# Shift rows of both token parities turned by one product of 48 columns

## The diff under test

The two products of 24 columns, one for each parity, become one product of 48 columns. The result has 48 rows of 125 instead of 24 rows of 250, and so have its copy and its store; the layout in DRAM stays the same. Side 1's turn moves behind the value products pv(3) of the same slot.

```diff
-        sh_rows = sb("sh_rows", [2 * 3 * PAIRS, SIDES, NT], BF16)
+        sh_rows = sb("sh_rows", [R * 2 * 3 * PAIRS, SIDES, P], BF16)
...
-                sp.dma_start(shift_parts[side].rearrange("m a g c -> (m a g) c"),
+                sp.dma_start(shift_parts[side].rearrange("m a g (r c) -> r (m a g) c", r=R),
                              sh_rows[:, side, :]).then_inc(shift_stored[side], 16)
...
+                    if slot == 2 and on("D"):
+                        pv(3, d, kd)
                     if slot == 2:
                         if on("C"):
                             wait(pe, sh_low[1], c + 1)
...
                             shift_turn(1)
-                    if slot == 2 and on("D"):
-                        pv(3, d, kd)
...
             def shift_turn(side):
 
-                for r in range(R):
-                    last = pe.matmul(m1[0:2 * 3 * PAIRS, r * P:(r + 1) * P],
-                                     sh_parts[:, side, r].rearrange("p m a g -> p (m a g)"), id16[0:P, 0:P],
-                                     start=True, stop=True)
-                last.then_inc(shT_ready[side], 1)
+                pe.matmul(m1[0:R * 2 * 3 * PAIRS, 0:P], sh_parts[:, side].rearrange("p r m a g -> p (r m a g)"), id16[0:P, 0:P],
+                          start=True, stop=True).then_inc(shT_ready[side], 1)
...
-                act.copy(sh_rows[:, side, :], m1[0:2 * 3 * PAIRS, 0:NT]).then_inc(shT_taken[side], 1)
+                act.copy(sh_rows[:, side, :], m1[0:R * 2 * 3 * PAIRS, 0:P]).then_inc(shT_taken[side], 1)
```

## The computation

```python
x_origin, x_emap, x_lbp = jnp.split(x, 3, axis=1)         # 250 tokens each
h = cross_attn(x_origin, x_emap) + cross_attn(x_origin, x_lbp)
#   cross_attn: layer norm; q from x_origin, k and v from the other side; 8 heads of 8;
#   softmax(q k^T / 8) v; output projection
h = h + attn(_layernorm(h))                                # one masked head of 64
h = h + ffn(_layernorm(h))                                 # one of 32 experts for each token
```

## Baseline

| | |
|---|---|
| time, median of 3 runs | 1427.03 us (1426.83 to 1427.27) |
| profiled execution | 1426.53 us |
| its span | 1424.7 us |
| TensorE busy | 1369.3 us, 96% |
| VectorE, ScalarE, GpSimd busy | 75%, 69%, 53% |
| mean share of DMA in use | 22.7% |
| the turns (L625) | 256 products, median 218 ns each |
| the copies (L672) | 128, median 341 ns each |

### One profiled run, no edit

How to read it: one execution, slowest core, us unless ns; L and a number is a source line. 1 busy time by engine, 2 the same in 40 slices (tenths; PEclk the granted TensorE clock), 3 DMA queues, 4 the chain that set the end, 5 groups by cost and what they waited for, 6 DMA issues and landing times.

```text
span 1424.7 us, 42213 instructions
## 1 busy us (share of the span) xinstructions
PE 1369.3 (96%) x14349; PEld 954.5 (67%) x14349; DVE 1069.9 (75%) x2394; ACT 976.1 (69%) x1796; POOL 760.0 (53%) x1796
## 2 busy tenths in 40 slices
PE   4999999999999999999999999999999999999996
PEld 2457667677677766767767676776776776677664
DVE  3677877877777787887787787788778778778742
ACT  1467676777777777777777777777777777777662
POOL 2455555555555555555555555555555555555331
PEclk9899999999999999999999999999999999999996
DMA  2222222222212212222221221221222222122100
GB/s 64 63 63 64 47 57 64 52 48 64 60 43 61 64 45 57 64 49 51 64 58 43 63 63 46 57 64 46 54 64 55 46 63 63 44 60 58 33 7 6
DMA packets 108042, 76.07 MB, mean 53 GB/s; under 512 B 56389, under 2 KB 107846, under 8 KB 108010
## 3 DMA queue, kind: packets, MB, share of 16 engines
q1 hardware_dynamic: 108010, 75.65, 22.7%
HBM read 51.52 MB, written 24.06 MB: 53 GB/s over the span
## 4 chain that ended last, share of the span: by engine, by line
PE 91%; issue 3%; DMA 2%; SPq 1%; DVE 1%; ACT 1%; POOL 1%; POOLq 0%; DVEq 0%; ACTq 0%
PE o_bank L415 17%; PE exp_bank L399 12%; PE m L641 9%; PE max_bank L384 8%; PE m L454 5%; PE m L587 4%; PE m L519 4%; PE m L424 4%; PE m L566 4%; PE m L509 4%; PE m L426 3%; PE m L554 3%; PE m L464 2%; PE m L494 2%; PE m L634 2%
## 5 line engine op out<-in xcount | busy, mean ns | idle before, releaser
L819 DVE TENSOR_REDUCE neg_max<-max_bank 125x4 f32<-125x1000 f32 x512 | 612.0, 1195 | 53.9 <-PE max_bank L384 43.1
L666 ACT ACTIVATE probs<-exp_bank 125x1000 f32<-125x1000 f32 x512 | 513.0, 1002 | 143.0 <-PE exp_bank L399 142.7
L415 PE MATMUL o_bank<-probs,v_aug 125*32 125x250 f32 x4096 | 273.4, 380 | 0.0
L399 PE MATMUL exp_bank<-q_stack,k_stack 51*125 51x250 bf16 (+1 forms) x2048 | 219.4, 293 | 6.4 <-issue 4.1
L384 PE MATMUL max_bank<-k_stack,q_stack 48*125 48x250 bf16 x2048 | 198.3, 271 | 5.9 <-DMA k_stack<-k_parts 4.2
L1011 POOL TENSOR_TENSOR st<-st,minus_half 125x2 f32<-125x2 f32 (+1 forms) x192 | 175.6, 915 | 15.1
L399 PEld LDWEIGHTS exp_bank<-q_stack,k_stack 51*125 51x125 bf16 (+1 forms) x2048 | 97.6, 131 | 102.5 <-issue 78.5
L415 PEld LDWEIGHTS o_bank<-probs,v_aug 125*32 125x32 f32 x4096 | 118.8, 110 | 66.3 <-issue 32.5
L1043 POOL TENSOR_TENSOR z_parts<-z_rest,z_parts 128x500 bf16<-128x500 f32 x64 | 68.4, 1068 | 168.8 <-DVE z_parts L853 168.8
L1025 POOL TENSOR_TENSOR sh_parts<-neg_max,one 125x16 bf16<-125x16 f32 x128 | 27.6, 216 | 227.7 <-DVE neg_max L819 225.7
L641 PE MATMUL m<-x_rows,w_sb 128*128 128x250 f32 x512 | 145.7, 408 | 1.5 <-ACT x_rows L730 0.8
(11 more groups left out here) (113 smaller groups left out, 2455.1 us busy)
## 6 DMA issues: line engine op xcount, KB each, us to landing
x_in<-x SPq DMA_DIRECT2D x64, 187.5 KB
k_parts<-z_parts SPq DMA_DIRECT2D x128, 93.8 KB, 3.0
k_stack<-k_parts SPq DMA_DIRECT2D x128, 93.8 KB
k_stack<-k_parts SPq DMA_DIRECT2D x128, 62.5 KB
q_parts<-z_parts SPq DMA_DIRECT2D x64, 93.8 KB, 2.4
q_stack<-q_parts SPq DMA_DIRECT2D x128, 46.9 KB
q_stack<-shift_parts SPq DMA_DIRECT2D x256, 5.9 KB
q_stack<-q_parts SPq DMA_DIRECT2D x128, 31.2 KB
```

Of the source, the lines that this page charges most:

```text
L399: last = pe.matmul(exp_bank[0:P, m, kt * NT:(kt + 1) * NT], k_stack[k][at:at + rows, side, pair, kt * P:(kt + 1) * P], q_stack[k][at:at + ...
L415: last = pe.matmul(o_bank[32 * j:32 * j + 32, side * NT:(side + 1) * NT], v_aug[k][:, side * R + kt, head, :], probs[:, head, kt, :], star ...
L666: act.activation(probs[:, head:head + 2].rearrange("p h k q -> p h (k q)"), exp_bank[0:P, :, 0:R * NT], ACT.Exp, scale=SCALE).then_inc(exp ...
L819: dve.tensor_reduce(neg_max[:, side].rearrange("p r (m g) -> p m r g", g=PAIRS)[:, :, :, pair], max_bank[0:P, :, 0:R * NT].rearrange("p m ...
```

## On the chip

Slower: a run takes 0.67% more time than it did.

The changed kernel is slower: 1436.91 us, median of 5 runs (1432.96 to 1442.54), beside 1427.27 us for the kernel before in the same comparison; the ratio is 1.0067, 95% interval 1.0040 to 1.0094. The medians of the kernel before differ a little between comparisons (1427.27, 1428.85, 1429.45 us), so ratios are taken inside a comparison only.

What follows compares the result with a forecast made beforehand. The prediction took TensorE as the bound and summed 0.05 to 0.07 us saved in each of 64 batches to 3 to 4.5 us; 1427.0 less 4 gave 1423 us, range 1417 to 1429.

Steps and rivals of the forecast that it cites:

- I expect no new wait.: Side 1's store starts later, but shift loads were issued by 719.41 for a slot 8 several us on: no new wait.
- One product less saves 0.05 us on side 0 and 0.02 on side 1.: Turn after pv(1), side 0: about 0.05 us saved, perhaps partly given back; after pv(3), side 1: 0.02 us, perhaps nothing.
- strongest way to the other side: At each turn, 48-column product shares no time with value products, costs about 0.05 us more than assumed: 1430 us; slower 0.16.
- TensorE bounds the kernel, so the sum is made of its starts.: Where the change acts, TensorE is busy for 96% of the span and the chain of waits lies on it for 91%.

## Looking back

### Why the prediction was wrong

The forecast was 1423 us, with 1417 to 1429 as the range; 1436.9 was measured, 0.67% over the kernel before.

**The main cause: the start.** The new form (one product of 48 columns, its copy and store of 48 rows, side 1's turn behind the value products) in the six start-up iterations lets TensorE's granted clock fall there, and that is most of the loss. The forecast multiplied one iteration from the middle by 64 and left the start out. In the profiled executions 6.9 of 9.8 us are lost before VectorE writes the first batch (133.05 us instead of 126.16). TensorE's granted clock is 0.66 between 50 and 60 us and 0.51 between 90 and 100, at its lower level for most of that, where the kernel before had 1.00. With the new form in the six start-up iterations alone the kernel took 0.49% more than the kernel before; with the old form there and the new one everywhere else, 0.13% more. The mean granted clock of all runs agrees: its median is 0.980 in the changed kernel, 0.984 to 0.985 before, and 0.985 again with the old form in the start-up.

**"I expect no new wait."** That step failed. The forecast checked the room in the middle of the run, where the shift rows have several microseconds, and no wait came there indeed. At the start the rows of side 0 are the last thing to arrive, and TensorE waited 0.81 and 0.69 us for them ahead of its scores; after each of these waits the clock fell. The forecast gave the store of 48 rows a later start and no price. It holds SyncE for 0.64 us instead of 0.30, and the loads behind it come later after its start, by 0.4 us for side 0 (2.30 instead of 1.90) and by 0.8 for side 1 (2.12 instead of 1.32). What sets off the falls stays open in part. Of the 1.22 us by which the rows came late ahead of the first wait, 0.84 arose before the store was issued. With the old products and only the store cut into two of shorter pieces, side 0's loads came as late (2.29 us), and that kernel took 0.10% more (-0.01 to 0.21%), so the store alone does not account for the loss. The later turn alone cost nothing that shows (ratio 1.0004). The new product, copy and store with the turn at its old place took 0.34% more (0.22 to 0.45%). Which of these parts, or which two together, lose the clock wasn't separated.

**One product less saves 0.05 us on side 0 and 0.02 on side 1.** Wrong in its sign. The 48-column product takes 0.165 to 0.169 us, where the pair of 24-column ones took 0.073 and 0.091 over the value products. The pair ran beside the value products: on side 0 it started 0.87 us after their start, while the 48-column product starts after 0.98, like the full-width ones. The forecast named this as its strongest way to the other side, but took it for the less likely one and priced such a turn at about 0.10 us, too little; both turns got dearer, by 0.09 and 0.08 us. A rule of the Trainium skill speaks for it (TensorEngine Tiling (Array Packing), Key Properties): a change of tiling mode drains TensorE. If the value products, 32 columns wide, run in tiles of that width, 24 columns fit such a tile and 48 don't; the starts at 0.87 and 0.98 us agree with it, though no run here shows the mode.

**TensorE bounds the kernel, so the sum is made of its starts.** Too coarse where the change acts. Of the 0.24 us that TensorE is late at the one-hot products behind side 0's turn, 0.03 are left at the projection behind them, because that projection waits for ScalarE's copy of the turned rows, which in the kernel before began only when ScalarE was through with its exponentials; the copy got 0.08 us shorter. So the iteration lengthens by only 0.025 us, 1.5 us in 57 iterations. By the same rows a cheaper turn on side 0 would have had to pass this copy before it saved anything; no run tried it.

**The end.** The last 1.4 us of the profiled difference are no sure effect. The changed kernel took 101.48 us there and the kernel before 100.06; but with the changed rest and the old start-up it was 100.09, and with the old form everywhere behind the start-up 100.99.

### What to carry to other kernels

A pipelined kernel whose fill is padded with filler products has a second time budget beside its iteration: before moving work there, look at the windows of the first hundred microseconds and at who arrives last in them, not only at an iteration of the middle. Compare the mean granted clock of many runs, as one profile shows one of several possible starts. Fewer and wider products aren't cheaper by themselves; next to 32-column products, a narrow pair that starts among them can cost half of one wider product. And where one engine's work is read by another that comes late for its own reasons, time taken from the first engine isn't time saved.

### What the runs showed that was not expected

- A store of the same 12,000 B, cut into 48 rows of 250 B instead of 24 of 500, doubled its issue (0.30 to 0.64 us, medians of 128). Until the loads that wait for it were issued it took 0.8 us longer where they follow directly, and 0.4 us where other issues lie between.
- Which wait brings the clock down isn't plain from these runs: waits of 0.81 and 0.69 us in the changed kernel were followed by a fall, one of 1.01 us in the kernel before, one of 1.28 us with only the order changed and one of 1.49 us with only the start-up changed were not. With more filler products the fall came behind a wait of 2.53 us in the next iteration, with 13 us at the lower level.
- The loss at the start is uneven from run to run. The changed kernel and the one with only its start-up changed have the same first six iterations; the profiled execution of the first waited for shift rows until 49.57 and 87.02 us, that of the second until 66.09 and 85.52 us. With the start-up alone changed, 12 runs lay between 1429.1 us (mean granted clock 0.986) and 1449.3 us (0.971).
